# A two-layer graph-attention kernel: loads at the start regrouped, late rows read in PSUM, a new order of steps

## What was changed

- The loads of `w2`, `W_hand`, `W` and the turned `W_hand` and `W` go from ScalarE's queue to SyncE's, once x of batch 1 has landed. The two adjacency loads stay on ScalarE's queue, once x of batch 2 has landed.
- `x_in` has three places instead of two, so that x of batch 2 needs no place of a former batch; a load of x waits until the one two batches before has landed.
- For batches 13 to 15 in the masked layers, the row stays in its PSUM bank: ScalarE scales it from there for all four tiles, without a copy to SBUF, and VectorE makes tile 0 with one operation too. The bank is free only when all four tiles are made.
- `o2_t` has six places instead of four.
- Batch 0's transposes wait for each of the four normalised tiles by itself.
- The transposes that only keep TensorE running at the start are 10 and 4 instead of 10 and 12; the score columns of layer 1 come before the first transposes.
- The order lists of all five engines are new. The diff shows their first lines; the rest are rearrangements of the same steps.

```diff
 O1_DEPTH = 3
-O2_DEPTH = 4
+O2_DEPTH = 6
 GAT1_DEPTH = 2
-
-
-ALONE = 1
+X_DEPTH = 3
+
+
+SCALED = (13, 14, 15)
 
 
 HALVED = (13, 14, 15)
 
 
-WARM = (10, 12)
+WARM = (10, 4)
...
 "sync":
-        load.0 load.1 weights load_again.0 load.2 load_again.1 load.3 load_t.3 load.4 load_t.4 load.5 row0.3
+        load.0 load.1 weights load_again.0 load.2 load.3 weights_rest load.4 load.5 load_t.3 load_t.4 row0.3
+        load.6 load.7 load.8 row0.4 load_t.5 row0.5 row0.6 load.9 load.10 row1.3 load_t.6 row0.7 row0.8 load.11
...
 "scalar":
-        weights root1.0 turn1.0 root1.1 mlp1_0.0 mlp1_1.0 root1.2 h1_0.0 h1_1.0 turn1.1 h1_2.0 h1_3.0 turn1.2
-        mlp1_0.1 root1.3 mlp1_1.1 mlp1_0.2 h1_0.1 h1_1.1 h1_2.1 args1.0 mlp1_1.2 row1.0 root1.4 h1_3.1 args1.1
+        weights root1.0 turn1.0 root1.1 mlp1_0.0 mlp1_1.0 h1_0.0 turn1.1 root1.2 adjacency mlp1_0.1 h1_1.0
+        mlp1_1.1 h1_2.0 turn1.2 h1_3.0 root1.3 mlp1_0.2 mlp1_1.2 h1_0.1 h1_1.1 h1_2.1 args1.0 h1_3.1 row1.0
...
 "vector":
-        constants stats1.0 vectors norm1.0 stats1.1 scores1 norm1.1 ones stats1.2 norm1.2 max1.0 scores23
-        stats1.3 norm1.3 edgeless args1.0 stats1.4 prob1_0.0 prob1_1.0 prob1_2.0 prob1_3.0 norm1.4 max1.1
+        constants stats1.0 vectors ones norm1.0 stats1.1 norm1.1 scores1 stats1.2 stats1.3 norm1.2 max1.0
+        norm1.3 args1.0 stats1.4 edgeless prob1_0.0 prob1_1.0 prob1_2.0 prob1_3.0 max1.1 stats1.5 args1.1
...
 "tensor":
-        warm_0 warm_1 turn1.0 scores1 mlp1_0.0 mlp1_1.0 scores23 turn1.1 h1_0.0 h1_1.0 h1_2.0 h1_3.0 turn1.2
+        warm_0 scores1 turn1.0 warm_1 mlp1_0.0 mlp1_1.0 turn1.1 h1_0.0 h1_1.0 h1_2.0 mlp1_0.1 mlp1_1.1 h1_3.0
...
-        x_in = sb("x_in", [P, 2, C, D])
+        x_in = sb("x_in", [P, X_DEPTH, C, D])
...
-                self.row_loaded = slots(f"row_loaded{k}")
-                self.unmasked = signal(f"unmasked{k}", ALONE)
-                self.scaled_row = signal(f"scaled_row{k}", C - ALONE)
+                self.row_loaded = slots(f"row_loaded{k}", [n for n in ROW_BY_TENSOR[k] if n in HALVED] if L.masked else ())
+                self.unmasked = signal(f"unmasked{k}", 1, without=SCALED)
+                self.scaled_first = signal(f"scaled_first{k}", 1, without=[n for n in range(B) if n not in SCALED])
+                self.scaled_row = signal(f"scaled_row{k}", C - 1)
...
-            **{f"row{L.k + 1}": lambda b, L=L: sig[L].row_loaded.landed(b) for L in layers},
+            "row1": lambda b: s1.row_loaded.landed(b),
+            **{f"row{L.k + 1}": lambda b, L=L: sig[L].prob_ready.at(b, C) if stays(b, L) else sig[L].row_loaded.landed(b) for L in (gat2, gat3)},
...
+        def stays(b, L):
+
+            return L.masked and not b.passed and b.n in HALVED and b.n in ROW_BY_TENSOR[L.k]
+
+        def row_of(b, L):
+            return bank_of(f"row{L.k + 1}", b)[:] if stays(b, L) else L.row[:, b.slot]
+
+        def row_there(b, L):
+            return sig[L].row_filled.at(b, 1) if stays(b, L) else sig[L].row_loaded.landed(b)
+
+        def first_scaled(b):
+
+            return 0 if b.n in SCALED else 1
...
+            def load_rest(b):
+                sp.wait_ge(*x_loaded.landed(Batch.nth(1)))
+                sp.dma_start(w2_sb[:], w2.rearrange("(k p) f -> p k f", p=P)).then_inc(s_w2, 16)
+                sp.dma_start(turned_w[:, 4], whand_t).then_inc(s_turned23, 16)
+                sp.dma_start(turned_w[:, 5], wl1_t).then_inc(s_turned23, 16)
+                sp.dma_start(whand_sb[:, 0, 3:D + 3], whand).then_inc(s_rest, 16)
+                sp.dma_start(wl1_sb[:, 0, 3:D + 3], wl1).then_inc(s_rest, 16)
+
+
             def load_x(b):
-                if b.first > 0 and (b.passed or b.n - 2 in TURNED):
-                    sp.wait_ge(*normed_ready[0].at(b if b.passed else Batch.nth(b.n - 2), -C if b.passed else C))
-                elif b.first > 0:
-                    sp.wait_ge(*stats_done[0].two_back(b))
-                sp.dma_start(x_in[:, b.slot], x_v[b.n]).then_inc(x_loaded.sem(b), 16)
+                if b.passed:
+                    sp.wait_ge(*normed_ready[0].two_back(b))
+                elif b.n >= X_DEPTH:
+                    former_b = Batch.nth(b.n - X_DEPTH)
+                    sp.wait_ge(*(normed_ready if turned(former_b) else stats_done)[0].at(former_b, C))
+                if not b.passed and b.n > 1:
+                    sp.wait_ge(*x_loaded.two_back(b))
+                sp.dma_start(x_in[:, b.of(X_DEPTH)], x_v[b.n]).then_inc(x_loaded.sem(b), 16)
...
-                act.dma_start(turned_w[:, 4], whand_t).then_inc(s_turned23, 16)
-                act.dma_start(turned_w[:, 5], wl1_t).then_inc(s_turned23, 16)
+                act.wait_ge(s_const, CONSTANTS)
+
+            def load_adjacency(b):
+                act.wait_ge(*x_loaded.landed(Batch.nth(2)))
                 act.dma_start(adj_sb[:], adj.rearrange("(c p) j -> p c j", c=C)).then_inc(s_adj, 16)
                 act.dma_start(adj_t_sb, adj_t.rearrange("(c p) j -> p c j", c=C)).then_inc(s_adj_t, 16)
-                act.dma_start(w2_sb[:], w2.rearrange("(k p) f -> p k f", p=P)).then_inc(s_w2, 16)
-                act.dma_start(whand_sb[:, 0, 3:D + 3], whand).then_inc(s_rest, 16)
-                act.dma_start(wl1_sb[:, 0, 3:D + 3], wl1).then_inc(s_rest, 16)
-                act.wait_ge(s_const, CONSTANTS)
...
-                if t == ALONE:
-                    act.wait_ge(*s.row_loaded.landed(b))
+                if t == first_scaled(b):
+                    act.wait_ge(*row_there(b, L))
                     if b.first > 0:
                         act.wait_ge(*s.g_filled.two_back(b))
-                nc.scalar.activation(L.prob_of(b)[:, t], L.row[:, b.slot], ACT.Copy,
-                                     scale=L.buv[:, b.slot, 2, t:t + 1]).then_inc(s.scaled_row.sem, 1)
+                nc.scalar.activation(L.prob_of(b)[:, t], row_of(b, L), ACT.Copy,
+                                     scale=L.buv[:, b.slot, 2, t:t + 1]).then_inc(
+                    (s.scaled_first if t == 0 else s.scaled_row).sem, 1)
...
             def prob_alone(b, L):
 
                 s = sig[L]
-                p = L.prob_of(b)
+                p = L.prob_of(b)[:, 0]
                 prob_free(b, L)
-                for t in range(ALONE):
-                    nc.vector.tensor_scalar(p[:, t], L.row[:, b.slot], L.buv[:, b.slot, 2, t:t + 1],
-                                            L.buv[:, b.slot, 1, t:t + 1], ALU.mult, ALU.max).then_inc(
-                        s.unmasked.sem, 1)
-                for t in range(ALONE):
-                    dve.wait_ge(*s.unmasked.at(b, t + 1))
-                    nc.vector.tensor_tensor(p[:, t], p[:, t], mask_t[:, t], ALU.min).then_inc(s.prob_ready.sem, 1)
+                nc.vector.tensor_scalar(p, row_of(b, L), L.buv[:, b.slot, 2, 0:1], L.buv[:, b.slot, 1, 0:1],
+                                        ALU.mult, ALU.max).then_inc(s.unmasked.sem, 1)
+                dve.wait_ge(*s.unmasked.at(b, 1))
+                nc.vector.tensor_tensor(p, p, mask_t[:, 0], ALU.min).then_inc(s.prob_ready.sem, 1)
 
             def prob_scaled(b, L, t):
 
                 s = sig[L]
                 p = L.prob_of(b)[:, t]
-                dve.wait_ge(*s.scaled_row.at(b, t - ALONE + 1))
+                dve.wait_ge(*(s.scaled_first.at(b, 1) if t == 0 else s.scaled_row.at(b, t)))
...
-                if factored(L, general):
+                if not factored(L, general):
+                    general_prob(b, L)
+                elif first_scaled(b) == 0:
+                    prob_scaled(b, L, 0)
+                else:
                     prob_alone(b, L)
-                else:
-                    general_prob(b, L)
...
-                pe.wait_ge(*normed_ready[0].at(b, C))
                 filled = free("turn1", b)
                 for c in range(C):
+                    if c == 0 or b.first == 0:
+                        pe.wait_ge(*normed_ready[0].at(b, c + 1 if b.first == 0 else C))
```

More of the change, by code:

```diff
@@ new lines @@
+        load.6 load.7 load.8 row0.4 load_t.5 row0.5 row0.6 load.9 load.10 row1.3 load_t.6 row0.7 row0.8 load.11
+        load.12 load_t.7 row1.4 load_again.1 row0.9 row1.5 load_t.8 load.13 load_t.9 load.14 load_again.2
+        row2.2 row2.3 row3.1 load_t.10 load.15 row0.10 result.0 row2.4 load_again.3 row2.5 row1.6 row3.2
+        row0.11 row0.12 row1.7 load_again.4 load_t.11 row3.3 load_t.12 load_again.5 row1.8 result.1 row0.13
+        row2.6 row3.4 row1.9 load_again.6 row3.5 result.2 load_t.13 row2.7 load_again.7 result.3 row1.10
@@ new lines @@
+        root1.11 args3.0 args1.5 att1_0.4 root2.1 att1_1.4 row3.0 elu1_0.4 mlp2.3 h2_0.2 turn2.1 att1_2.4
+        att1_3.4 h2_1.2 prob3_1.0 elu1_1.4 h2_0.3 args2.2 h3_0.1 h2_1.3 prob3_2.0 prob3_3.0 h3_1.1 mlp1_0.6
+        args2.3 att1_0.5 att1_1.5 elu1_0.5 args3.1 att1_2.5 prob2_1.2 att1_3.5 elu1_1.5 prob2_2.2 mlp1_1.6
+        prob2_3.2 att3_0.0 att3_1.0 prob2_1.3 prob2_2.3 elu3.0 mlp2.4 root1.12 att2_0.2 prob2_3.3 att2_1.2
```

(78 more changed lines are left out.)

235 lines of the change are left out of this document (82 added, 153 removed).

## The computation

```python
def _gat(inp, adj_mask, W, a):
    h = inp @ W
    f1, f2 = h @ a[:F_, 0], h @ a[F_:, 0]
    e = leaky_relu(f1[:, :, None] + f2[:, None, :], 0.2)
    if adj_mask is not None:
        e = where(adj_mask[None, :, :] > 0, e, -9e15)
    return elu(softmax(e, axis=2) @ h)

h = maximum(layernorm(x), 0)                       # x (16, 512, 128), adj (512, 512) int32
r = relu(h @ mlp1_w + mlp1_b)
o = elu(_gat(relu(r), None, W_fc, a_fc)) + r       # layer 1, 256 wide, no mask
r = relu(o @ mlp2_w + mlp2_b)
x = x + relu(elu(_gat(relu(r), adj, W_hand, a_hand)) + r)   # layer 2, 128 wide, masked
h = maximum(layernorm(x), 0)
x = x + _gat(h, adj, L1_W, L1_a)                   # layer 3, 128 wide, masked
```

## The kernel as it stood

| what | before |
|---|---|
| time, median of 3 runs | 438.98 us (438.85 to 441.4) |
| the profiled execution: its time, its span | 439.2 us, 437.3 us |
| PE busy, share of the span | 415.3 us, 95% |
| PE weight loads (overlap the matmuls) | 355.3 us, 81% |
| DVE busy | 360.2 us, 82% |
| ACT busy | 317.6 us, 73% |
| mean granted TensorE clock | 0.983 |
| PE busy from 45 to 300 us | 255.00 of 255.00 us |
| PE busy from 300 to 380 us | 79.92 of 80.00 us |
| PE busy, DVE busy from 410 to 420 us | 5.76 us, 8.68 us of 10 (granted clock 0.59) |

### Profiler output for the unedited kernel

The page is one execution under the profiler, slowest core; times in us unless marked ns, Lnnn a source line. Parts: engine busy times, 40 slices in busy tenths (PEclk is TensorE's granted clock), DMA queues, the critical chain, the costliest instruction groups (busy, mean ns, idle before and its releaser), DMA issues.

```text
span 437.3 us, 8690 instructions
## 1 busy us (share of the span) xinstructions
PE 415.3 (95%) x2530; PEld 355.3 (81%) x2530; DVE 360.2 (82%) x1230; ACT 317.6 (73%) x761; POOL 25.3 (6%) x53
## 2 busy tenths in 40 slices
PE   5899999999999999999999999999999999989682
PEld 5578779887888899797998878988988899869572
DVE  5589688987798997988797978878988888899963
ACT  2445776877787878597867878677877877799663
POOL 0000000000000000000000000101000010010000
PEclk9999999999999999999999999999999999999867
DMA  8733322343223231222433312221221132201001
GB/s 269 224 110 96 127 74 91 98 123 96 75 94 96 55 121 50 76 89 72 105 55 93 123 49 75 74 50 43 80 73 26 50 97 74 72 2 49 25 0 52
DMA packets 39299, 36.13 MB, mean 83 GB/s; under 512 B 4048, under 2 KB 30288, under 8 KB 39248
## 3 DMA queue, kind: packets, MB, share of 16 engines
q1 hardware_dynamic: 36400, 32.51, 25.2%
q10 hardware_dynamic: 2848, 3.02, 2.1%
HBM read 31.20 MB, written 4.32 MB: 81 GB/s over the span
## 4 chain that ended last, share of the span: by engine, by line
issue 53%; PE 28%; DVE 8%; POOL 4%; ACT 3%; DMA 1%; ACTq 1%; POOLq 0%; DVEq 0%
PE bank L1330 8%; PE bank L1417 7%; PE bank L1319 5%; POOL fmax L671 4%; PE bank L1366 2%; DVE prob L1122 2%; PE bank L1309 2%; DMA x_in<-in_x 1%; PE bank L1348 1%; DVE u L1174 1%; PE bank L1338 1%; DVE stats L964 1%; PE bank L1358 1%; ACT e L842 1%; ACT y L834 1%
## 5 line engine op out<-in xcount | busy, mean ns | idle before, releaser
L1417 PEld LDWEIGHTS bank<-ext,prob 128*128 128x128 f32 x1024 | 122.0, 194 | 6.1 <-issue 3.4
L1417 PE MATMUL bank<-ext,prob 128*128 128x129 f32 x1024 | 125.3, 278 | 1.1 <-DVE prob L1122 0.6
L1330 PE MATMUL bank<-ext,prob 128*128 128x257 f32 x512 | 118.6, 381 | 0.1
L1330 PEld LDWEIGHTS bank<-ext,prob 128*128 128x128 f32 x512 | 94.7, 190 | 18.1 <-issue 5.7
L1122 DVE SCALAR_TENSOR_TENSOR prob<-prob,square,mask_t 128x512 f32<-128x512 f32 x96 | 69.4, 742 | 2.6 <-ACT prob L793 2.4
L793 ACT ACTIVATE prob<-row,square 128x512 f32<-128x512 f32 x96 | 66.4, 718 | 1.5 <-DMA row<-row_scratch 1.3
L1319 PE MATMUL bank<-wfc_sb,o_t 128*128 128x259 f32 x256 | 63.0, 382 | 0.2
L1319 PEld LDWEIGHTS bank<-wfc_sb,o_t 128*128 128x128 f32 x256 | 46.5, 190 | 10.5 <-issue 4.0
L842 ACT ACTIVATE e<-y,minus_one 128x512 f32<-128x512 f32 (+1 forms) x70 | 47.8, 684 | 1.6
L1174 DVE SCALAR_TENSOR_TENSOR u<-e,y 128x512 f32<-128x512 f32 (+1 forms) x70 | 44.3, 636 | 5.0 <-issue 2.9
L671 POOL PARTITION_ALL_REDUCE fmax<-fmax_col x48 | 24.7, 518 | 394.9 <-DVE fmax_col L1054 394.9
(11 more groups left out here) (89 smaller groups left out, 488.8 us busy)
## 6 DMA issues: line engine op xcount, KB each, us to landing
row<-row_scratch SPq DMA_DIRECT2D x36, 256.0 KB, 3.3
moments_row<-moments_scratch SPq DMA_DIRECT2D x13, 512.0 KB, 3.8
x_in<-in_x SPq DMA_DIRECT2D x16, 256.0 KB, 4.3
x_res<-in_x SPq DMA_DIRECT2D x16, 256.0 KB, 4.3
out<-y_out SPq DMA_DIRECT2D x16, 256.0 KB, 3.0
normed<-in_x_t SPq DMA_DIRECT2D x13, 256.0 KB, 4.2
row_scratch<-square_t SPq DMA_DIRECT2D x144, 0.5 KB
adj_sb<-in_adj ACTq DMA_DIRECT2D x1, 1024.0 KB, 7.5
```

The costliest lines, as they stand in the source:

```text
L1330: last = nc.tensor.matmul(filled[:, 0:H + 1], gat1.targets(b, t, c), gat1.features_and_one(b, t), start=(t == 0), stop=(t == C - 1))
L1417: last = nc.tensor.matmul(filled[:, e * (D + 3):e * (D + 3) + D + 1], L.targets(b, t, c), L.features_and_one(b, t), start=(t == 0), stop=( ...
```

## On the chip

The edit saved 1.0% of the run time.

The changed kernel takes 435.97 us, median of 6 runs (434.77 to 436.15), against 440.73 us for the kernel before in the runs beside it (438.85 to 441.4). The ratio is 0.9896, with a 95% interval of 0.9879 to 0.9914: about 4.6 us faster, a gain of 1.04% whose interval reaches to both sides of 1%.

What follows compares the result with a forecast made beforehand. TensorE was taken to bound the kernel, almost without idle time from about 30 to 380 us, so only the ends could give: 438.98 - 3.7 (start) - 1.6 (end) = 433.7 us, range 430.5 to 437.5 us.

Steps and rivals of the forecast that it cites:

- The root behind the moments: At the start, ScalarE begins batch 0's root right after its moments at 5.01 us, not at 6.92: 1.9 us.
- The third place for x and the adjacency: Near the start, batch 2's x loads at once without the adjacency beside it, shortening TensorE's 1.93 us wait: 1.5 us.
- The sum of the start: All gains reckoned at the kernel's start, from ScalarE's earlier root, batch 2's earlier x and batch 0's transposes: 3.7 us.
- transposing batch 0 tile by tile: At the start, batch 0's transposes wait for each normalised tile by itself: perhaps 0.3 us.
- The new order: Across all engines, the rearranged order lists were counted as nothing by themselves.
- The late rows: At the end, six rows of the last three batches stay in PSUM; VectorE sheds 3.3 us, perhaps half reaching the end: 1.6.
- The feared way to a slower kernel: At the end, TensorE waits for all six longer-held PSUM banks: 13.0 us, giving 446.7; slower by over 1% had chance 0.07.

## Review

### Why the prediction was right in its sum and where its parts were off

**The main cause is the moving of seven loads away from the start of ScalarE's queue, with the adjacency held back.** With this alone on the old order, and only two places for x, a step late in the kernel (the first matmuls of layer 2 of batch 14, here the late step) came 2.80 us earlier than in the kernel before, 379.40 for 382.20 us, and the ratio was 0.9925. With the whole change the late step came 2.91 us earlier and the ratio was 0.9896. With the loads put back in the otherwise changed kernel the late step came at 380.77 us and the ratio rose to 0.9932.

The forecast was 433.7 us from 438.98, a gain of 5.3 us. The kernel took 435.97 us, inside the forecast range of 430.5 to 437.5 us, with a ratio of 0.9896, about 4.6 us; the kernel before took 440.73 us in the runs beside it. That it would be faster by over 1% had been given a chance of 0.58, and 1.04% with an interval to both sides of 1% leaves this undecided. TensorE is full between 30 and 380 us in both kernels, so, as predicted, only the two ends could give: 2.91 us came from the start and 1.39 us from the end, where 3.7 and 1.6 had been reckoned. That the sum came so near is in part luck, since its terms were off in both directions.

- **The root behind the moments (reckoned 1.9 us).** With seven loads fewer to issue, ScalarE was to begin batch 0's normalising as soon as the moments were there. That was right for ScalarE and too much for TensorE. The root, ScalarE's first step there, started at 5.22 instead of 6.92 us, within 0.2 us of the end of the moments. But TensorE had waited only 0.88 us for batch 0 in the kernel before, because its warming transposes ran until 8.57 us. With the loads moved on the old order (two places for x) batch 0's layer 1 matmuls started at 12.57 instead of 13.68 us, 1.11 us earlier; with the whole change it was 0.43 us.
- **The third place for x and the adjacency (reckoned 1.5 us).** Batch 2's x, issued earlier and with no adjacency beside it, was to shorten a wait of TensorE. The wait is gone whole, 1.93 us. The step named two causes, and in the runs either was enough. With the loads moved the place adds nothing that can be told: with three places the late step came at 379.24 us, with two at 379.40. There the landing did it. Beside the two megabytes of adjacency and other weights x of batch 2 took 6.3 us to land in the kernel before, until 15.6 us; with the loads moved and two places it took 2.8 us, until 10.4 us. With the loads put back and three places it was issued as early as 3.8 us and took 9.0 us, but was there at 12.8 us, before VectorE came to it at 13.52 us. The Trainium skill, page "DMA: Bandwidth & Descriptors", section "Issuing engines are not separate DMA queues", says that transfers of all issuing engines run on the same 16 DMA engines and interleave, and that another queue saves only the issuing time; these landing times agree.
- **The sum of the start (reckoned 3.7, came 2.91 us).** The missing part is TensorE's pace, which the forecast had left out. The change put the score columns (matmuls 3 columns wide) ahead of batch 0 and cut the warming transposes; TensorE's first steps, up to the MLP of batch 0, then took up to twice the time they took before. With the old first steps back in the changed kernel, batch 0's layer 1 matmuls started at 12.60 instead of 13.25 us, the late step came 0.68 us earlier, at 378.61 us, and the ratio was 0.9866. With more transposes alone and the score columns still ahead nothing was won (0.9900). So the start could have given 3.59 us, close to what had been reckoned; the 0.3 us for transposing batch 0 tile by tile was not tried by itself.
- **The new order (reckoned as nothing).** As it stands it adds little to the loads in the start, since the loads alone give 2.80 of the 2.91 us on the old order. But it is not worthless: with TensorE's old first steps the changed kernel reached the late step 0.63 us before the loads alone on the old order did (378.61 for 379.24 us), and its own first steps lose this again. With the loads put back the late step still came 1.43 us earlier than before; how much of this is the third place and how much the order is not shown.
- **The late rows (reckoned 1.6 us for the end).** The rows of the last three batches were to be read in PSUM, without a copy and with one VectorE operation less, and half of what VectorE sheds was to reach the end. That was right in mechanism and too high in size. VectorE shed 3.5 us, where 3.3 had been reckoned, but under a quarter of it reached the end. From the late step to batch 14's last row it took 30.08 us with the rows read in PSUM, 31.19 us with the rows copied again in the new order, and 31.11 us in the kernel before: 1.11 us for the rows, and nothing for the order. Of this 0.79 us was lost again, as TensorE then waited 1.23 instead of 0.44 us for the normalised tiles of batch 15. On the last row the four tiles were ready 3.50 us after the transposes instead of 3.97, another 0.47 us. That makes 0.79 us for the rows. The rest of the 1.39 us is not theirs: between batch 14's last row and batch 15's the granted clock (the share of TensorE's full speed) was 0.60 in the changed kernel and 0.50 in the kernel before, and TensorE was busy 6.68 instead of 7.58 us there.
- **The feared way to a slower kernel.** A row's PSUM bank is held until all its tiles are made, and TensorE might have waited for the banks, by 13.0 us at worst. No such wait shows: behind the late step the changed kernel's TensorE waited longest for ScalarE's squares (3.11 us, as before) and for normalised tiles of VectorE (1.23 us), and only 0.3 us in all for tiles of attention weights.

### What to carry to other kernels

A load that nobody needs yet costs twice at the start: its issue holds up the engine whose queue carries it, and its bytes hold up the load that somebody does need. Ask of a late buffer when it lands and when it is wanted. Here an earlier issue and a freer road each brought it in time, and two cures for one wait do not add. An engine that starts earlier wins only as much as the next one was really waiting for it: about 1 us here, not 1.9. And when steps are reordered at the start, look at how long the same matmuls take afterwards: here the order on TensorE changed its pace as well as its waits.

### What the runs showed of the hardware that was not expected

**The pace of TensorE's first steps changed with their order, and the clock column doesn't show it.** After 22 transposes of 128 columns in a row, the next four transposes took 0.64 us and the four MLP matmuls 1.95 us. After 10 transposes, eight matmuls of 3 columns, and eight more transposes, without a pause between them, the same MLP matmuls took 3.04 us, and the four transposes of batch 0 1.09 us. With eight transposes more ahead of them the MLP matmuls took 2.07 us. Yet the granted clock reads 1.00 in this stretch of the changed kernel:

```profile
6.00:12.00 6.00, 6.00 (x20) 4.33 (x21) 4.78 (x26) 1.65 (x4) 0.00 (x0) 1.00 0.74 201
```

So the pace is read here from the durations alone. The Trainium skill, page "TensorE: Matmul & The Clock Gate", section "Part 4: PE-mode transpose", says that the full clock does not engage for transposes in TensorE's transpose mode. Here 22 transposes against the identity and nothing else stood ahead of the faster steps; the profile records them as MATMUL and does not show the mode, but if it is that one, these rows don't agree with the page.

**The same steps, moved by 3 us, met a lower clock.** In the kernel before with the loads moved and two places, the granted clock fell shortly before 384 us to 0.50, the lower of the two levels (1.2 of 2.4 GHz), in a stretch in which TensorE was busy for 1.12 us of 2 and then 1.03 of 2:

```profile
380.00:382.00 2.00, 1.12 (x9) 0.69 (x6) 1.93 (x8) 1.97 (x5) 0.00 (x0) 1.00 0.01 4
382.00:384.00 2.00, 1.03 (x7) 1.03 (x8) 1.76 (x7) 1.97 (x7) 0.35 (x1) 0.87 0.00 0
384.00:386.00 2.00, 2.00 (x11) 2.00 (x10) 1.33 (x5) 1.30 (x4) 0.00 (x0) 0.50 0.03 8
```

In the kernel before, the same steps with the same two waits of TensorE (0.98 and 0.88 us) kept the clock:

```profile
382.00:384.00 2.00, 1.12 (x9) 0.85 (x8) 1.93 (x9) 1.83 (x4) 0.00 (x0) 1.00 0.00 0
384.00:386.00 2.00, 1.02 (x8) 0.83 (x9) 1.97 (x6) 1.94 (x7) 0.10 (x1) 1.00 0.02 4
```

The fall lengthened the way from the late step to batch 14's last row by 1.37 us, from 31.11 to 32.48 us, and took back about half of what the start had given in that execution; with three places it did the same (32.48 us). Not every execution of these kernels is like that. With two places, four of the seven had a mean granted clock of 0.979, the profiled one among them, and spans of 435.0 to 436.9 us; two had 0.989, and 433.0 and 433.6 us. Whether this fall is what parts them is not shown, as only one was profiled. The kernel before varies as well, from 0.975 to 0.987 in the runs beside these.
